# Attention values: keys of a head split in 128 and 37, four value passes in place of six

## Chip, cores and metric

The kernel runs on one NeuronCore of one Trainium2 chip. The metric is device time in microseconds (us) of one execution, of which the median over runs is quoted.

## What is computed

32 sequences of 165 tokens (36 image patches, a class token and 128 text tokens) of width 192 go through a patch embedding, an attention block and a feed-forward block of 8 experts, two of them chosen for each token. The part that the change is about is the attention:

```
q, k, v = split(layernorm(h) @ W_qkv + b_qkv)     # 8 heads of width 192
energy  = einsum('bhqd,bhkd->bhqk', q, k)         # 165 x 165 a head
attn    = softmax(energy, axis=-1) / sqrt(192)
out     = einsum('bhal,bhlv->bhav', attn, v)      # the value product
h       = h + out.reshape(b, n, 8 * 192) @ W_proj + b_proj
```

All of it is float32. The kernel reaches that with float32r operands: it keeps each one as a high part and a low part, and a product a x b is summed in PSUM from a_high x b_high, a_high x b_low and a_low x b_high.

## The kernel before, in words

There are three stages: the embedding and the splitting of the weights (about 85 us), the loop over the 32 sequences (to about 1770 us), and the experts. Each engine has its own program, written by hand, and they meet in semaphores. The stages before and after the loop are not touched.

**A turn of the loop** handles sequence i: attention and output product of i, routing of sequence i - 1, q, k and v products of i + 1. All engines follow `STEPS` (L35), s = 2 to 10. TensorE does in step s, in this order: `scores(s)` of head s (L1576 by way of `passes`), `probs_turn(s - 2)` (L1735), which transposes the probabilities of head s - 2 into the one PSUM bank for it, `pv(s - 3)` (L1745), the value product, and `v_product(s - 4)` for the next sequence. Then come the eight q and k products of the next sequence, the last v product and `project(1)`, half of the output product. Scores of heads 0 and 1 run at the end of the turn before. Nearly every matmul is issued by the helper `passes`, so all of them have the line L1576.

**The softmax of a head** goes over four engines: `maxes` on VectorE (L1317) takes the largest entry of a row, `exps` on ScalarE (L979) the exponentials and row sums, `invs` on VectorE (L1321) their reciprocals, `normed` on GpSimd (L787 to L791) multiplies the probabilities by them in place, `probs_turn` transposes, `probs_t_h` on ScalarE (L983) copies the high part into `pt2_h`, `probs_t_l` on VectorE (L1323) writes the low part `pt2_l`. GpSimd has other work between the heads, in program order: normed(0), normed(1), `ln2_scale`, normed(2), normed(3), `rms_scale`, normed(4), `ln1_start`, normed(5), `residual` (L779), normed(6), `ln1_apply` (L735, L736, twice each), normed(7), then ranking and four scatters. VectorE does in step s: `maxes(s)`, `invs(s - 1)`, `probs_t_l(s - 2)`, `o_low(s - 3)` (L1334, L1335), `v_low(s - 4)` (L1231), and in some steps norms or routing, among them `ln2_apply` (L1245) in step 3, which waits for `ln2_scale`. ScalarE does `probs_t_h(s - 2)`, `exps(s)`, `o_high(s - 3)` (L996, L997), `v_evac(s - 4)` (L964).

**The value product of a head.** The 165 keys are split in 83 and 82 (T0 and T1), and a row of `probs` has one more, zero column. `probs_turn` makes four transposes of 83 x 83: two halves of the queries, two of the keys. `pv` runs, for both halves of the keys, v_high x p_high, v_high x p_low and v_low x p_high. The head's 192 columns are cut in 128 and 64 (weights of 128 and of 64 columns), so a head takes 12 matmuls of 168 columns, each over 83 rows.

**The loads.** v goes through memory (`v_rows`), since a head's rows lie across its chunks: SyncE stores each chunk (`store_v`, L568) and loads the heads in two halves of four (`load_v`, L575): four DMAs of 288 KB, high and low part by two halves of the keys. Behind `load_v(i, 1)` on SyncE's queue stand `next_h`, `store_tokens`, the load of `h_res`, and, after waits for the loads, the stores of the next chunks.

At the start of the loop GpSimd clears the padding of the buffers (`pads`, L820 to L824), each piece with a wait before the next; VectorE, ScalarE and the first norm wait for the end of that.

## Time and profile before

| what | us |
|---|---|
| median of 3 runs | 2345.26 |
| lowest, highest | 2339.01, 2349.66 |
| the profiled execution, its time | 2338.04 |
| its span in the trace | 2335.8 |
| TensorE busy with matmuls | 2082.9 (89%) |
| VectorE, ScalarE, GpSimd busy | 1546.4, 1189.8, 1144.6 |
| value passes (three groups of 1024 at L1576), busy | 275.6 + 265.1 + 263.8 |
| `normed`, 256 operations at L791, busy | 187.5 |
| TensorE idle before the transposes of `probs_turn` | 64.9, of it 42.8 for `normed` |

Busy times of TensorE count a matmul from its start to its modelled end, and matmuls overlap in the pipeline; what one costs in a row of them is the distance from its start to the start of the next, which the timeline shows. PE is TensorE with its matmuls and PEld its weight loads, DVE is VectorE, ACT ScalarE, POOL GpSimd, SPq the queue of SyncE. Names are those of the program without buffer numbers, so pt_h is `pt2_h`.

### The profile page before, as it was taken

What the parts mean: (1) busy time and instruction counts of PE and PEld (TensorE: products, weight loads), DVE (VectorE), ACT (ScalarE), POOL (GpSimd) and SP (SyncE); (2) the same over time, 40 slices, a digit from 0 to 9 for tenths busy, and PEclk for the clock granted to TensorE, in tenths of its full rate; (3) what the DMA queues carried; (4) which work ended last, traced back from release to release, by engine and by line L of the source; (5) the groups of instructions that cost most, each with busy time, mean ns of one, the idle gap of its engine ahead of it and who ended that gap; (6) DMA issues with size and microseconds to landing.
All of it is one profiled execution on the core that took longest, in us unless ns stands there. A gap on an engine that the chain in (4) does not pass through costs nothing.

```text
span 2335.8 us, 58638 instructions
## 1 busy us (share of the span) xinstructions
PE 2082.9 (89%) x18574; PEld 1989.9 (85%) x18574; DVE 1546.4 (66%) x5133; ACT 1189.8 (51%) x3994; POOL 1144.6 (49%) x2150
## 2 busy tenths in 40 slices
PE   3578999999999999999999999999995789999997
PEld 3568999889899998989999899999995788888887
DVE  3445677777767777776777777767774566766663
ACT  3335555555555555555555555555552444444443
POOL 0122445445444544554454455445444376677767
PEclk9769999999999999999999999999997899999999
DMA  9476544454454445444444544444451333333322
GB/s 213 87 215 168 130 109 107 109 124 114 113 126 115 107 109 125 110 112 127 119 107 109 123 113 111 123 123 104 109 125 42 65 69 69 66 63 70 70 44 24
DMA packets 306781, 249.27 MB, mean 107 GB/s; under 512 B 86370, under 2 KB 299457, under 8 KB 306673
## 3 DMA queue, kind: packets, MB, share of 16 engines
q1 hardware_dynamic: 249660, 217.42, 37.2%
q0 software_dynamic: 41984, 19.26, 6.3%
q10 hardware_dynamic: 15093, 12.03, 1.9%
q8 instruction: 23, 0.38, 0.1%
q14 instruction: 21, 0.17, 0.0%
HBM read 121.53 MB, written 108.18 MB: 98 GB/s over the span
## 4 chain that ended last, share of the span: by engine, by line
issue 32%; PE 25%; POOL 18%; DVE 14%; ACT 6%; DMA 3%; POOLq 1%; ACTq 1%; SPq 0%; DVEq 0%
PE bank L1576 22%; POOL slot_rows L773 8%; POOL probs L791 3%; ACT probs L979 2%; DVE neg_max L1317 2%; DVE v_out L1231 1%; DVE zs L1498 1%; DVE o_l L1334 1%; DMA bias_raw<-in_L_attn_b_qkv 1%; DVE o_l L1335 1%; PE bank L1876 1%; POOL rs L717 1%; DVE z_row L1245 1%; PE bank L1741 1%; DVE zs L1497 1%
## 5 line engine op out<-in xcount | busy, mean ns | idle before, releaser
L791 POOL TENSOR_TENSOR probs<-probs,row_inv 83x330 f32<-83x330 f32 x256 | 187.5, 732 | 367.8 <-DVE row_inv L1321 363.2
L979 ACT ACTIVATE probs<-bank,neg_max 83x165 f32<-83x165 f32 x512 | 197.4, 390 | 273.0 <-DVE neg_max L1317 272.8
L1576 PE MATMUL bank<-pt_h,v_h 83*128 83x168 f32 (+1 forms) x1024 | 275.6, 271 | 0.0
L1576 PE MATMUL bank<-pt_l,v_h 83*128 83x168 f32 (+1 forms) x1024 | 265.1, 261 | 0.0
L1576 PE MATMUL bank<-pt_h,v_l 83*128 83x168 f32 (+1 forms) x1024 | 263.8, 261 | 0.0
L773 POOL DMA_INDIRECT slot_rows<-z_row,slot_i x128 | 220.3, 1721 | 40.3 <-issue 37.3
L872 POOL DMA_INDIRECT out_rows<-y_out,token_i x128 | 205.9, 1608 | 47.3 <-issue 39.2
L1576 PE MATMUL bank<-xt_l,wq_hb 128*128 128x166 f32 x768 | 212.6, 277 | 0.0
L1576 PE MATMUL bank<-xt_h,wq_h 128*128 128x166 f32 x768 | 211.0, 275 | 1.6 <-DVE o_l L1335 1.6
L1576 PE MATMUL bank<-xt_l,wq_h 128*128 128x166 f32 x768 | 211.1, 275 | 0.0
L1576 PE MATMUL bank<-xt_h,wq_l 128*128 128x166 f32 x768 | 210.8, 274 | 0.0
L1576 PE MATMUL bank<-xt_h,wq_hl 128*128 128x166 f32 x768 | 210.4, 274 | 0.0
L753 POOL TENSOR_TENSOR rt<-counts,base 83x16 f32<-83x16 f32 x32 | 7.0, 218 | 406.4 <-DVE r L1306 406.4
L964 ACT ACTIVATE v_out<-bank 96x384 fp32r<-96x384 f32 (+1 forms) x256 | 126.0, 493 | 139.6 <-PE bank L1576 130.9
L1334 DVE TENSOR_TENSOR o_l<-bank,o_h 128x84 fp32r<-128x84 f32 (+7 forms) x480 | 116.2, 242 | 110.8 <-ACT o_h L997 100.2
L1576 PE MATMUL bank<-zst_h,up_w 128*128 128x416 f32 x512 | 185.5, 362 | 2.6 <-DVE zst_l L1511 2.6
L1741 PE MATMUL bank<-ident,probs 83*83 83x83 f32 x1024 | 129.1, 249 | 64.9 <-POOL probs L791 42.8
L1741 PEld LDWEIGHTS bank<-ident,probs 83*83 83x83 f32 x1024 | 97.4, 154 | 104.7 <-issue 46.1
L1576 PE MATMUL bank<-zst_l,up_w 128*128 128x416 f32 x512 | 180.6, 353 | 0.0
L861 POOL TENSOR_TENSOR act_l<-act,act_h 128x416 fp32r<-128x416 f32 x128 | 149.1, 1496 | 58.9 <-ACT act_h L1095 58.7
L986 ACT CAST pt_h<-bank 83x332 fp32r<-83x332 f32 x256 | 111.2, 434 | 129.6 <-PE bank L1741 95.7
L1576 PEld LDWEIGHTS bank<-pt_h,v_h 83*128 83x128 f32 (+1 forms) x1024 | 170.8, 167 | 0.9
(248 smaller groups left out, 8211.1 us busy)
## 6 DMA issues: line engine op xcount, KB each, us to landing
v_rows<-v_out SPq DMA_DIRECT2D x128, 288.0 KB, 2.6
v_h<-v_rows SPq DMA_DIRECT2D x128, 288.0 KB, 3.9
v_l<-v_rows SPq DMA_DIRECT2D x128, 288.0 KB, 5.4
v_rows<-v_out SPq DMA_DIRECT2D x128, 240.0 KB, 3.0
q_h<-q_h SPq DMA_DIRECT2D x32, 330.0 KB, 3.5
slot_rows<-empty_row ACTq DMA_DIRECT2D x8, 1313.0 KB
zs_in<-slot_rows SPq DMA_DIRECT2D x32, 328.2 KB
up_raw<-in_L_ffn_w SPq DMA_DIRECT2D x8, 768.0 KB
```

The costliest lines, as they stand in the source:

```text
L717: step(nc.gpsimd.tensor_tensor(y, v, minus_half[0:T0, 0:2], ALU.pow))
L773: pool.indirect_dma_start(out=slot_rows, out_offset=bass.IndirectOffsetOnAxis(ap=slot_i[0:m, t, k:k + 1], axis=0), in_=z_row[0:m, t, :], i ...
L791: nc.gpsimd.tensor_tensor(p, p, row_inv[:, g, :].unsqueeze(2).to_broadcast([T0, 2, S]), ALU.mult).then_inc(probs_ready, 1)
L861: nc.gpsimd.tensor_tensor(act_l[:, c % 2, h, :], act[:, c % 2, h, :], act_h[:, c % 2, h, :].bitcast(F32), ALU.subtract).then_inc(act_low, 1)
L872: pool.indirect_dma_start(out=out, out_offset=bass.IndirectOffsetOnAxis(ap=token_i[:, c, t:t + 1], axis=0), in_=y_out[:, c % 2, t, :], in_ ...
L964: nc.scalar.activation(v_out[0:m, n % V_SLOTS, 0, :], src[0:m, 0:2 * D], ACT.Copy, scale=float(D) ** -0.5).then_inc(ring_act, 1)
L979: last = nc.scalar.activation(probs[:, g % 3, t, 0:S], src[:, t, 0:S], ACT.Exp, bias=neg_max[:, g, t:t + 1], accum_out=row_sum[:, g, t:t + 1])
L986: nc.scalar.copy(pt2_h[:, g % 2, :, 0:SP], src).then_inc(probs_t_high, 1)
L1317: nc.vector.tensor_reduce(neg_max[:, g, :].unsqueeze(2), src[:, :, 0:S], AXIS.X, ALU.max, negate=True).then_inc(max_ready, 1)
L1334: nc.vector.tensor_tensor(o_l[:, js, s_], main[:, i_, :], o_h[:, 0, js, s_].bitcast(F32), ALU.subtract)
L1576: last = nc.tensor.matmul(dst, lhs, rhs, start=start and n == 0, stop=stop and n == len(pairs) - 1)
L1741: last = nc.tensor.transpose(probs_t_bank[0:T0, kt * SP + t * T0:kt * SP + (t + 1) * T0], probs[:, g % 3, t, kt * T0:(kt + 1) * T0], ident ...
```

## The change

The keys of a head are split in 128 (`KEYS`) and a rest. The rest is laid out in groups of 42 rows (`REST`): 37 keys and five columns of `probs` that are zero.

- `probs` gets 170 columns. `normed` no longer works in place: it writes to a new buffer `probs_n` with 256 columns for each half of the queries: 128 for the first keys, then the rest three times (126 columns), and two that stay zero. That is two operations in place of one. `probs_n` has two buffers, so `normed(g)` also waits until head g - 2 is transposed.
- `probs_turn` still makes four transposes, of 83 queries x 128 columns.
- `probs_t_h` copies 128 rows in place of 83. `probs_t_l` is two operations: the low part of the first 128 keys to `pt2_l`, and, in place over the rest's high part, source + `low_rows` x high part. `low_rows` is -1 for rows 42 to 83 and 0 elsewhere, so the rest holds p_high (rows 0 to 41), p_low (42 to 83) and p_high again, all rounded to float32r.
- `v_rest` holds v_high, v_high and v_low of the rest below each other. One pass over it is all three products of the rest, so `pv` runs four passes in place of six, eight matmuls a head in place of twelve, each over 128 rows.
- `load_v` issues five DMAs in place of four: 128 rows of the high and the low part, and three of 42 rows. One of them has a semaphore of its own (`v_again`), for which SyncE and TensorE wait too.
- The pads gain `probs_n` and the last rows of `v_rest`; three operations make `low_rows`.

```diff
-        v_h = sa("v_h", [LOAD, HEADS, 2, D], F32R)
-        v_l = sa("v_l", [LOAD, HEADS, 2, D], F32R)
+        v_h = sa("v_h", [KEYS, HEADS, D], F32R)
+        v_l = sa("v_l", [KEYS, HEADS, D], F32R)
+        v_rest = sa("v_rest", [KEYS, HEADS, D], F32R)
...
-        probs = sa("probs", [T0, 3, 2, SP])
-        pt2_h = sa("pt2_h", [T0, 2, 2, QP], F32R)
-        pt2_l = sa("pt2_l", [T0, 2, 2, QP], F32R)
+        probs = sa("probs", [T0, 3, 2, KEYS + REST])
+        probs_n = sa("probs_n", [T0, 2, 2, 2 * KEYS])
+        pt2_h = sa("pt2_h", [KEYS, 2, 2, QP], F32R)
+        pt2_l = sa("pt2_l", [KEYS, 2, QP], F32R)
+        low_rows = sa("low_rows", [KEYS, 1])
...
+                heads = slice(HALF * t, HALF * t + HALF)
                 for a, dst in enumerate((v_h, v_l)):
-                    for kt in range(2):
-                        sp.dma_start(dst[:, HALF * t:HALF * t + HALF, kt, :].bitcast(F32),
-                                     head_rows(a, HALF * t, kt)).then_inc(v_loaded[t], 16)
+                    sp.dma_start(dst[:, heads, :].bitcast(F32), head_rows(a, HALF * t, 0, KEYS)).then_inc(v_loaded[t], 16)
+                for n, a in enumerate((0, 0, 1)):
+                    sp.dma_start(v_rest[REST * n:REST * n + REST, heads, :].bitcast(F32),
+                                 head_rows(a, HALF * t, KEYS, REST)).then_inc(v_again[t] if n == 1 else v_loaded[t], 16)
...
                 pool.wait_ge(inv_ready, i * HEADS + (g + 1))
-                p = probs[:, g % 3, :, 0:S]
-                nc.gpsimd.tensor_tensor(p, p, row_inv[:, g, :].unsqueeze(2).to_broadcast([T0, 2, S]), ALU.mult).then_inc(probs_ready, 1)
+                if g >= 2 or not (isinstance(i, int) and i == 0):
+                    pool.wait_ge(probs_t_full, i * HEADS + (g - 1))
+                inv = row_inv[:, g, :].unsqueeze(2)
+                rest = probs_n[:, g % 2, :, KEYS:KEYS + 3 * REST].rearrange("p t (n s) -> p t n s", n=3)
+                nc.gpsimd.tensor_tensor(probs_n[:, g % 2, :, 0:KEYS], probs[:, g % 3, :, 0:KEYS], inv.to_broadcast([T0, 2, KEYS]), ALU.mult)
+                nc.gpsimd.tensor_tensor(rest, probs[:, g % 3, :, KEYS:].unsqueeze(2).to_broadcast([T0, 2, 3, REST]),
+                                        inv.unsqueeze(3).to_broadcast([T0, 2, 3, REST]), ALU.mult).then_inc(probs_ready, 1)
...
-                src = probs_t_bank[0:T0, 0:2 * SP].rearrange("p (t s) -> p t s", t=2)
-                nc.vector.tensor_tensor(pt2_l[:, g % 2, :, 0:SP], src, pt2_h[:, g % 2, :, 0:SP].bitcast(F32), ALU.subtract).then_inc(probs_t_low, 1)
+                src = probs_t_bank[:, 0:2 * SP].rearrange("p (t s) -> p t s", t=2)
+                high, rest = pt2_h[:, g % 2, 0, 0:SP], pt2_h[:, g % 2, 1, 0:SP]
+                nc.vector.tensor_tensor(pt2_l[:, g % 2, 0:SP], src[:, 0], high.bitcast(F32), ALU.subtract)
+                nc.vector.scalar_tensor_tensor(rest, rest.bitcast(F32), low_rows[:], src[:, 1], ALU.mult, ALU.add).then_inc(probs_t_low, 1)
...
                 pe.wait_ge(v_loaded[g // HALF], i * 64 + 64)
+                pe.wait_ge(v_again[g // HALF], i * 16 + 16)
+                high, low, rest = pt2_h[:, g % 2, 0, :], pt2_l[:, g % 2, :], pt2_h[:, g % 2, 1, :]
                 for d0, d1, col in ((0, 128, 0), (128, D, QP)):
-                    pairs = []
-                    for kt in range(2):
-                        ph, pl = pt2_h[:, g % 2, kt, :], pt2_l[:, g % 2, kt, :]
-                        vh, vl = v_h[0:T0, g, kt, d0:d1], v_l[0:T0, g, kt, d0:d1]
-                        pairs += [(vh, ph), (vh, pl), (vl, ph)]
-                    last = passes(dst[0:d1 - d0, col:col + QP], pairs)
+                    vh, vl, vr = (v_[:, g, d0:d1] for v_ in (v_h, v_l, v_rest))
+                    last = passes(dst[0:d1 - d0, col:col + QP], [(vh, high), (vh, low), (vl, high), (vr, rest)])
```

On GpSimd, between normed(5) and the ranking of a turn (L779 is `residual`, L735 and L736 are `ln1_apply`), stood

```order
L791 TENSOR_TENSOR probs<-probs,row_inv 83x2x165 [waits inv_ready,pool_step]
L779 TENSOR_TENSOR h_res<-h_res,proj_bias 83x384 [waits res_loaded]
L791 TENSOR_TENSOR probs<-probs,row_inv 83x2x165 [waits inv_ready]
L735 TENSOR_SCALAR x_norm<-h_in,neg_mean,rs 83x192
L736 TENSOR_SCALAR x_norm<-h_in,neg_mean,rs 83x64
L735 TENSOR_SCALAR x_norm<-h_in,neg_mean,rs 83x192
L736 TENSOR_SCALAR x_norm<-h_in,neg_mean,rs 83x64
L791 TENSOR_TENSOR probs<-probs,row_inv 83x2x165 [waits inv_ready]
```

and now stand

```order
L803 TENSOR_TENSOR probs_n<-probs,row_inv 83x2x128 [waits probs_t_full,inv_ready,pool_step]
L804 TENSOR_TENSOR probs_n<-probs,row_inv 83x2x126
L788 TENSOR_TENSOR h_res<-h_res,proj_bias 83x384 [waits res_loaded]
L803 TENSOR_TENSOR probs_n<-probs,row_inv 83x2x128 [waits probs_t_full,inv_ready]
L804 TENSOR_TENSOR probs_n<-probs,row_inv 83x2x126
L744 TENSOR_SCALAR x_norm<-h_in,neg_mean,rs 83x192
L745 TENSOR_SCALAR x_norm<-h_in,neg_mean,rs 83x64
L744 TENSOR_SCALAR x_norm<-h_in,neg_mean,rs 83x192
L745 TENSOR_SCALAR x_norm<-h_in,neg_mean,rs 83x64
L803 TENSOR_TENSOR probs_n<-probs,row_inv 83x2x128 [waits probs_t_full,inv_ready]
L804 TENSOR_TENSOR probs_n<-probs,row_inv 83x2x126
```

The order of the pieces is the same; each `normed` is two operations and waits for one semaphore more. On TensorE, `probs_turn` and `pv` of a head (shapes are those of the output) were

```order
L1741 MATMUL bank<-ident,probs 83x83 [waits probs_ready,probs_t_low]
L1741 MATMUL bank<-ident,probs 83x83 x3
L1576 MATMUL bank<-pt_h,v_h 128x168 [waits v_loaded0,probs_t_low,ring_dve]
L1576 MATMUL bank<-pt_l,v_h 128x168
L1576 MATMUL bank<-pt_h,v_l 128x168
L1576 MATMUL bank<-pt_h,v_h 128x168
L1576 MATMUL bank<-pt_l,v_h 128x168
L1576 MATMUL bank<-pt_h,v_l 128x168
L1576 MATMUL bank<-pt_h,v_h 64x168
```

with five more of 64x168 behind them, and are now

```order
L1762 MATMUL bank<-ident,probs_n 128x83 [waits probs_ready,probs_t_low]
L1762 MATMUL bank<-ident,probs_n 128x83 x3
L1597 MATMUL bank<-pt_h,v_h 128x168 [waits v_loaded0,v_again0,probs_t_low,ring_dve]
L1597 MATMUL bank<-pt_l,v_h 128x168
L1597 MATMUL bank<-pt_h,v_l 128x168
L1597 MATMUL bank<-pt_h,v_rest 128x168
L1597 MATMUL bank<-pt_h,v_h 64x168
L1597 MATMUL bank<-pt_l,v_h 64x168
L1597 MATMUL bank<-pt_h,v_l 64x168
L1597 MATMUL bank<-pt_h,v_rest 64x168
```

Nothing moved past anything here; four of twelve matmuls are gone, and the transposes write 128 rows.

## Rows read from the trace of the kernel before

**Rows 1.** Windows: head steps of two turns, core, us, busy (count) by engine, PEclk, DMA

```profile
1027.80:1059.00 31.20, 29.45 (x291) 27.55 (x290) 22.09 (x98) 16.57 (x76) 14.88 (x39) 1.00 0.55 141
1079.00:1110.20 31.20, 29.44 (x291) 27.52 (x290) 22.09 (x98) 16.55 (x76) 14.88 (x39) 1.00 0.54 141
```

**Rows 2.** Who waited for whom on TensorE, one turn, 1009.47 to 1060.69

```profile
PE bank L1741 <- POOL probs L791: 1.4, 3, 0.6
...
PE bank L1741 <- DVE pt_l L1326: 0.3, 1, 0.3
```

**Rows 3.** Chain of waits, 1021 to 1062: start, us, what

```profile
1034.15 0.98 DVE z_row L1245 x2
...
1046.81 0.50 DVE neg_max L1317
...
1050.33 0.73 POOL probs L791
```

**Rows 4.** Timeline of TensorE: start, us, operation; pv(3), transposes, q products

```profile
1042.09 0.27 PE L1576 MATMUL bank<-pt_l,v_h 83*128 83x168 f32 x1
1042.20 0.27 PE L1576 MATMUL bank<-pt_h,v_l 83*128 83x168 f32 x1
...
1042.65 0.24 PE L1576 MATMUL bank<-pt_h,v_h 83*64 83x168 f32 x1
...
1043.04 0.24 PE L1576 MATMUL bank<-pt_h,v_l 83*64 83x168 f32 x1
...
1029.35 0.45 PE L1681 MATMUL bank<-ident,x_norm 83*128 83x83 f32 x4
...
1038.00 0.46 PE L1741 MATMUL bank<-ident,probs 83*83 83x83 f32 x4
...
1012.09 0.27 PE L1576 MATMUL bank<-xt_h,wq_h 128*128 128x166 f32 x1
1012.20 0.27 PE L1576 MATMUL bank<-xt_h,wq_l 128*128 128x166 f32 x1
```

**Rows 5.** Timeline of GpSimd in the steps: normed(0), (1), (5), (6), (7) and neighbours

```profile
1029.41 0.73 POOL L791 TENSOR_TENSOR probs<-probs,row_inv 83x330 f32<-83x330 f32 x1 [4.17 <-DVE row_inv L1321]
1030.70 0.73 POOL L791 TENSOR_TENSOR probs<-probs,row_inv 83x330 f32<-83x330 f32 x1 [0.57 <-DVE row_inv L1321]
...
1044.36 0.73 POOL L791 TENSOR_TENSOR probs<-probs,row_inv 83x330 f32<-83x330 f32 x1 [0.16 <-POOL rs L725]
1045.05 1.01 POOL L779 TENSOR_TENSOR h_res<-h_res,proj_bias 83x384 f32<-83x384 f32 x1
1047.45 0.73 POOL L791 TENSOR_TENSOR probs<-probs,row_inv 83x330 f32<-83x330 f32 x1 [1.39 <-DVE row_inv L1321]
...
1049.56 0.38 POOL L736 TENSOR_SCALAR x_norm<-h_in,neg_mean,rs 83x64 f32<-83x64 f32 x1
1050.33 0.73 POOL L791 TENSOR_TENSOR probs<-probs,row_inv 83x330 f32<-83x330 f32 x1 [0.39 <-DVE row_inv L1321]
```

**Rows 6.** Groups by line and shape, GpSimd: busy us, mean ns | idle before

```profile
L779 POOL TENSOR_TENSOR h_res<-h_res,proj_bias 83x384 f32<-83x384 f32 x32 | 32.2, 1007 | 0.0
...
L763 POOL TENSOR_TENSOR slot_of<-rt 83x16 f32<-83x16 f32 x64 | 14.0, 218 | 5.0
```

**Rows 7.** Timeline of VectorE: probs_t_l in step 6 and the idle time behind it

```profile
1043.74 0.48 DVE L1326 TENSOR_TENSOR pt_l<-bank,pt_h 83x332 fp32r<-83x332 f32 x1
1045.16 0.18 DVE L1334 TENSOR_TENSOR o_l<-bank,o_h 128x21 fp32r<-128x21 f32 x1 [0.94 <-ACT o_h L997]
```

**Rows 8.** Timeline of SyncE's queue: the load of heads 4 to 7

```profile
1031.69 1.00 SPq L575 DMA_DIRECT2D v_l<-v_rows  x2
```

**Rows 9.** Timelines at the start of the loop: a large pad, TensorE's first transposes

```profile
89.87 1.21 POOL L823 MEMSET o_l<- 128x1328 f32 x1
...
100.08 0.78 PE L1681 MATMUL bank<-ident,x_norm 83*128 83x83 f32 x4 [15.51 <-POOL x_norm L736]
```

**Rows 10.** Windows: head steps of the last turn, columns as in rows 1

```profile
1743.50:1763.70 20.20, 17.23 (x186) 16.14 (x185) 14.36 (x63) 12.33 (x60) 10.14 (x21) 1.00 0.62 156
```

More of the change, by code:

```diff
@@ L38 @@
 V_SLOTS = 3
+KEYS = 128
+REST = 42
 LN_EPS = 1e-5
@@ L334, in build @@
         v_loaded = [sem(f"v_loaded{n}") for n in range(2)]
+        v_again = [sem(f"v_again{n}") for n in range(2)]
         scores_full = sem("scores_full")
@@ L612, in turn @@
                     return
-                for loaded in v_loaded:
+                for loaded, again in zip(v_loaded, v_again):
                     sp.wait_ge(loaded, i * 64 + 64)
+                    sp.wait_ge(again, i * 16 + 16)
                 store_v(part, i, 0, 1, 2, 3)
@@ L820, in _ @@
             pads = [q_h[:, :, ROWS:], q_l[:, ROWS:], q_l1[:], o_l1[:], k_h[:, ROWS:], k_l[:, ROWS:], k_hl[:, ROWS:],
-                    xt_h[:], xt_l[:], xt_l1[0:64, :], base[:], z_row[:], pt2_h[:, :, :, SP:], pt2_l[:, :, :, SP:]]
+                    xt_h[:], xt_l[:], xt_l1[0:64, :], base[:], z_row[:], pt2_h[:, :, :, SP:], pt2_l[:, :, SP:], probs_n[:], v_rest[96:, :, :]]
             for p in pads:
                 step(nc.gpsimd.memset(p.bitcast(F32) if p.dtype == F32R else p, 0.0))
+            step(nc.gpsimd.memset(low_rows[:], -1.0))
+            step(nc.gpsimd.affine_select(out=low_rows[:], in_=low_rows[:], compare_op=ALU.is_ge, fill=0.0, base=-REST,
+                                         pattern=[[0, 1]], channel_multiplier=1))
+            step(nc.gpsimd.affine_select(out=low_rows[:], in_=low_rows[:], compare_op=ALU.is_gt, fill=0.0, base=2 * REST,
+                                         pattern=[[0, 1]], channel_multiplier=-1))
             step(nc.gpsimd.memset(xt_l1[64:128, :].bitcast(F32), 1.0))
@@ L1738, in probs_turn @@
                 pe.wait_ge(probs_ready, i * HEADS + (g + 1))
-                for kt in range(2):
+                for part in range(2):
                     for t in range(2):
-                        last = nc.tensor.transpose(probs_t_bank[0:T0, kt * SP + t * T0:kt * SP + (t + 1) * T0],
-                                                   probs[:, g % 3, t, kt * T0:(kt + 1) * T0], ident[0:T0, 0:T0])
+                        last = nc.tensor.transpose(probs_t_bank[:, part * SP + t * T0:part * SP + (t + 1) * T0],
+                                                   probs_n[:, g % 2, t, part * KEYS:(part + 1) * KEYS], ident[0:T0, 0:T0])
                 last.then_inc(probs_t_full, 1)
```

9 lines of the change are left out of this document (4 added, 5 removed).

## The prediction

> **What bounds the kernel now.** I read the pass over the sequences first: the page's 40 slices show TensorE at nine tenths nearly throughout, so I looked at one turn of the loop at a time. The turns repeat: the head steps of the next one, 51.2 us later, show the same busy times to 0.02 us [rows 1]. A turn has two parts, 31.2 us of head steps, in which TensorE is busy for 29.45 us, and 20 us of q and k products and the last output product, in which it has no wait for GpSimd at all. That looks like a kernel bound by TensorE, and six value passes look like the thing to cut. The second view, who waited for whom on TensorE, qualifies it: in one turn TensorE stands 1.4 us for `normed` (GpSimd, L791) and 0.3 us for `probs_t_l` (VectorE, L1326) [rows 2]. Both waits are at `probs_turn`.
>
> The third view is the chain of waits through a turn [rows 3, 5]. It does not run through TensorE in the head steps. It goes `normed(1)` at 1030.70, the small GpSimd operations of `ln2_scale` behind it, `ln2_apply` on VectorE at 1034.15, then VectorE and ScalarE handing over to each other (largest entry of a head, exp, `o_high`, `o_low`, `v_low`, the next largest entry, as at 1046.81), and ends in `normed(7)` at 1050.33, for which TensorE then waits. Call it the softmax chain. Only at both ends does it touch TensorE: it starts from the scores of heads 0 and 1, and it releases the transposes of head 7. So two paths of equal length run beside each other, and a shorter TensorE alone moves little.
>
> **The change, part by part.** *Value passes.* Back to back, a pass with a 128-column weight follows the last after 0.11 us (1042.09 to 1042.20), one with a 64-column weight after 0.08 us (0.39 us from the first to the last of six, 0.078) [rows 4]. A head had six of each and gets four, so 2 x 0.111 + 2 x 0.078 = 0.378 us less, 3.0 us a turn, 97 us over 32 turns if all of it counted. Contraction over 128 rows in place of 83 I cost at nothing: the q products, with 128 rows and the same 128 columns, also follow each other after 0.11 us [rows 4]. The turned value pieces of both kinds lie on TensorE, which is why the chain matters.
>
> *Transposes.* Four a head before and after, but they now turn 128 columns of `probs_n`, not 83. The nearest row is `xt`, which turns 128 columns of 83 rows: its four take 0.45 us, the four of `probs_turn` 0.46 us [rows 4]. I take 0. The other end is a weight load that bounds as in the value passes, 0.11 in place of 0.07, so 0.16 us a head; of it only head 7's would lie on the path, 5 us in all. The Trainium skill (TensorE: Matmul & The Clock Gate, LDWEIGHTS) gives a load a time by its columns alone, 107 ns for 128, by which the four would take 0.43 us from start to start and the sum be 5 us higher; the trace doesn't agree for transposes, and the row decides.
>
> *The scaling on GpSimd.* Before, one operation over 330 elements a row, 0.73 us [rows 5]. Now two, over 256 and 252, the second through a pattern of 2 x 3 x 42 that reads the rest three times. A 16-element operation of the same kind takes 0.218 us [rows 6], so the rate at L791 is (0.732 - 0.218) / 314 = 1.64 ns an element, and the two take 0.61 + 0.61 us, less 0.04 us by which an operation starts before the last is over (L779 starts at 1045.05 behind one of 0.73 us from 1044.36) [rows 5]. So 1.18 us, and D, the growth of one `normed`, is 0.45 us, 0.46 with a little for the new wait. Lower end: no fixed part at all, 508 / 330 x 0.732 = 1.13, D = 0.39. Upper end: the rate of `residual`, whose operands are both full, (1.007 - 0.218) / 368 = 2.14 ns [rows 6], 1.41 us and D = 0.68; should the short runs of 42 cost more, I put the end at 0.9. I take 0.46, since L791 has the same kinds of operands (one full, one repeated). [...] The new wait of `normed` for the transposes two heads back costs nothing: they are issued a whole step (3 us) earlier. What is queued behind `normed` on GpSimd is what matters: `ln2_scale`, `rms_scale`, `ln1_start`, `residual`, `ln1_apply`.
>
> *Where D lands.* `normed(0)` grows into the 0.57 us of idle before `normed(1)` [rows 5] and delays only its own transposes. `normed(1)` ends D later, so `ln2_scale`, `ln2_apply` and with them the softmax chain come D later (`normed(2)` stands right behind `ln2_scale` and ends 2 D later, and TensorE waits for it). The chain carries D to `normed(6)`, which starts at 1047.45 + D and ends 2 D late. Behind it stand the four `ln1_apply` operations, over at 1049.94, and 0.39 us of idle before `normed(7)` [rows 5]. So `normed(7)` ends late by 3 D - 0.39 = 0.99 us, or by 2 D = 0.92 us if VectorE's part ends last. On TensorE only the value passes of heads 6 and 7 stand between its transposes and the q products: 2 x 0.378 = 0.76 us is gained there. What is saved for heads 0 to 5 turns into a longer wait for `normed`: TensorE comes to each `probs_turn` earlier and stands. A turn thus changes by 0.99 - 0.76 = **+0.23 us**; the balance is at D = 0.38.
>
> *The rest.* `probs_t_l` is two operations of 166 columns in place of one of 332 (0.48 us): I put it at 0.06 us more, one more start, between 0 and 0.1. In the steps VectorE then idles 0.94 us for `o_high` [rows 7], which hides it; were that cover gone it would be 0.06 x 8 a turn. ScalarE's copy has the same columns. The value loads are five DMAs in place of four with the same bytes. SyncE's queue issues those of heads 4 to 7 by 1032.7 [rows 8]; behind them stand `next_h`, `store_tokens`, the load of `h_res` and, after the waits on `v_loaded` and now `v_again`, the store of v chunk 0, which is itself ready only two steps later. `pv(4)` reads the loads a step after `pv(3)`, which ran from 1042 on [rows 4]. One more issue of about 0.5 us [rows 8] is covered by that; cost nothing, with 1 us a turn as the other end if a small load lands late.
>
> *Once, at the start.* The pads gain a memset of 1024 columns and one of 1536; 1328 columns take 1.21 us [rows 9], so 0.93 + 1.40 us. The three operations of one column for `low_rows` I put at 0.6 us, from the 0.218 us of the 16-element one. TensorE waits 15.51 us for `x_norm`, behind all of these, so **+3 us** are on the path.
>
> *Sum.* 30 middle turns and the last one (the same mechanism without x products, where TensorE is busy 17.2 of 20.2 us [rows 10]) at 0.23 are +7 us; the first turn, where other waits dominate, 0; the start +3. So +10 us. The profiled execution took 2338.04 us and would take 2348. The median of the three runs is 7.2 us above it; I predict against the median, 2345.26 + 10 = **2355 us**. A measurement of this kernel tells about 0.5% (11.7 us) from no change, so my forecast lies just inside that line.
>
> **Rivals.** (1) *GpSimd is cheap, and the tail gains.* If D is below 0.38, the gain of the last two value products is larger than what the chain loses. At D = 0.2 it is 0.4 - 0.76 = -0.36 us a turn, with the start -8 us, 2337. Even at D = 0 the chain holds `normed(7)` where it is, so the gain ends at -0.76 x 31 + 3 = -21 us, 2324. For it: L791 already takes less an element than L779 [rows 6]. Against: even without a fixed part D is 0.39. 18 in 100. (2) *TensorE is the bound after all*, the 97 us come in full or half, 2250 to 2300. For it: TensorE is busy 94% of the steps [rows 1]. Against: the waits of rows 2 and the chain of rows 3, which a shorter TensorE does not touch. 3 in 100. (3) *GpSimd is dear.* At the rate of `residual`, D = 0.68, a turn costs 3 x 0.68 - 1.15 = +0.89 us, +31 us in all, 2376; at D = 0.9 it is +1.55 us, 2396. 24 in 100. [...] (4) *The clock falls*, since TensorE would be busy about 26.4 of 31.5 us. Against: in the last turn it was busy 85% and the clock stayed at 1.00 [rows 10]. If it fell in the steps, many microseconds a turn; 2 in 100. (5) *Value loads late*, up to +1 us a turn, 2388; 3 in 100. That the change doesn't do what it says: it takes 42 keys, not 37, of which five have probability zero; that costs nothing new.
>
> **How the numbers follow.** The forecast, D from 0.39 to 0.6, has 50 in 100; its own range is +0.02 to +0.65 us a turn, 2349 to 2368. The range from 2328 takes in most of rival 1, that to 2392 most of 3 and 5. Faster by over 0.5% (below 2333.5): rival 2 and 12 of rival 1, 0.15. Slower by over 0.5% (above 2357): 17 of the forecast's 50, and rivals 3, 4 and 5, 0.46. Within: the other 33 of the forecast and 6 of rival 1, 0.39.
>
> **What would show it.** The two operations of `normed` should last about 1.2 us together; value passes keep 0.11 and 0.08 us spacing and are eight a head; TensorE's wait for GpSimd at `probs_turn` should grow from 1.4 to some 4 us a turn and its busy time fall by about 3 us; a turn should last 51.4 us; GpSimd's first `x_norm` should start about 3 us later. A turn shorter than 51 us, or transposes of head 7 that don't wait for `normed(7)`, would prove me wrong; so would a wait that names a load.

## The result, and the profile after

The changed kernel takes **2373.32 us** (median of 4 runs, 2370.69 to 2374.62), the kernel before in the same rounds 2346.26 us (2339.01 to 2349.66): ratio **1.0118**, 95% interval 1.0092 to 1.0144. It is 27 us slower; 2355 was forecast, with a range of 2328 to 2392. The profiled execution took 2374.62 us, its span is 2372.9.

The page of the kernel after, engines and groups (busy us, mean ns of one | idle before it and what ended that):

```profile
PE 2013.8 (85%) x17550; PEld 1910.3 (81%) x17550; DVE 1612.1 (68%) x5389; ACT 1194.1 (50%) x3994; POOL 1260.3 (53%) x2411
...
L803 POOL TENSOR_TENSOR probs_n<-probs,row_inv 83x256 f32<-83x256 f32 x256 | 156.1, 610 | 313.4 <-DVE row_inv L1340 255.5
L1762 PE MATMUL bank<-ident,probs_n 83*128 83x83 f32 x1024 | 129.4, 251 | 169.6 <-POOL probs_n L804 135.8
...
L804 POOL TENSOR_TENSOR probs_n<-probs,row_inv 83x252 f32<-83x252 f32 x256 | 155.3, 607 | 0.0
```

TensorE has 1024 instructions fewer and is busy 69 us less (2082.9 before), and its transposes stand 135.8 us for GpSimd (42.8 before). What it was spared, and more, came back as waiting. The same for one turn of the loop, who waited for whom on TensorE, 1034.5 to 1086.65, to be held beside rows 2:

```profile
PE bank L1762 <- POOL probs_n L804: 4.6, 6, 1.1
...
PE bank L1762 <- DVE pt_h L1347: 0.4, 1, 0.4
```

Windows of the kernel after: two turns, the head steps of the second, and two stretches of 2 us in these. Columns as in rows 1:

```profile
1055.68:1107.83 52.15, 46.27 (x441) 43.65 (x439) 38.58 (x145) 29.11 (x107) 28.28 (x65) 1.00 0.43 113
1107.83:1160.01 52.18, 47.60 (x440) 45.07 (x438) 38.63 (x145) 29.24 (x107) 28.28 (x66) 0.97 0.43 113
...
1107.83:1139.03 31.20, 27.36 (x245) 25.14 (x242) 23.22 (x105) 17.11 (x77) 18.41 (x47) 0.95 0.50 139
...
1107.83:1109.83 2.00, 0.99 (x14) 0.86 (x12) 1.57 (x9) 1.15 (x6) 1.95 (x4) 1.00 0.34 79
...
1111.83:1113.83 2.00, 2.00 (x16) 2.00 (x16) 1.50 (x4) 1.21 (x6) 1.72 (x6) 0.50 1.01 249
```

A middle turn is 52.15 us long, from `normed(0)` to the next, where it was 51.20: **+0.95 us a turn**, 29 us over 31 turns. The start of the loop adds what follows (timelines of GpSimd's pads and of TensorE's first transposes, kernel after):

```profile
94.16 0.95 POOL L837 MEMSET probs_n<- 83x1024 f32 x1
95.17 1.38 POOL L837 MEMSET v_rest<- 32x1536 f32 x1
...
103.74 0.78 PE L1702 MATMUL bank<-ident,x_norm 83*128 83x83 f32 x4 [18.66 <-POOL x_norm L745]
```

TensorE's idle time ahead of `x_norm` was 15.51 us [rows 9], so +3.2. Turns and start make 32 us. The spans of the two traces are 37 us apart (2335.8 and 2372.9), the medians 27: the stretch up to the third turn differs by several microseconds from trace to trace of kernels whose work there is nearly the same (the third `normed(0)` is at 260.95 us in the kernel before as profiled, at 267.7 and 268.1 in two variants of it, `b_res` and `b_late` below), so the turns are the firm part of this account.

**Where the turn grew.** GpSimd's timeline of one turn of the kernel after, with `normed(0)`, (1), (2), (5), (6), (7) and what stands between the last three. Rows 5 is its counterpart:

```profile
1055.68 0.60 POOL L803 TENSOR_TENSOR probs_n<-probs,row_inv 83x256 f32<-83x256 f32 x1 [4.18 <-DVE row_inv L1340]
1056.25 0.60 POOL L804 TENSOR_TENSOR probs_n<-probs,row_inv 83x252 f32<-83x252 f32 x1
...
1057.46 0.61 POOL L804 TENSOR_TENSOR probs_n<-probs,row_inv 83x252 f32<-83x252 f32 x1
...
1060.70 0.61 POOL L803 TENSOR_TENSOR probs_n<-probs,row_inv 83x256 f32<-83x256 f32 x1
1061.27 0.62 POOL L804 TENSOR_TENSOR probs_n<-probs,row_inv 83x252 f32<-83x252 f32 x1
...
1072.89 1.00 POOL L788 TENSOR_TENSOR h_res<-h_res,proj_bias 83x384 f32<-83x384 f32 x1
1074.95 0.61 POOL L803 TENSOR_TENSOR probs_n<-probs,row_inv 83x256 f32<-83x256 f32 x1 [1.06 <-DVE row_inv L1340]
...
1077.46 0.38 POOL L745 TENSOR_SCALAR x_norm<-h_in,neg_mean,rs 83x64 f32<-83x64 f32 x1
1077.83 0.61 POOL L803 TENSOR_TENSOR probs_n<-probs,row_inv 83x256 f32<-83x256 f32 x1
1078.40 0.62 POOL L804 TENSOR_TENSOR probs_n<-probs,row_inv 83x252 f32<-83x252 f32 x1
```

And VectorE's, the same turn of the kernel after: `ln2_apply`, then the small operations of the routing that stand ahead of the largest entry of head 7 (L1286 is `rt[:, 0] = logits - r1[:, 0]`, two operands in SBUF, 16 elements a row):

```profile
1060.78 1.22 DVE L1264 TENSOR_SCALAR z_row<-h_mid,mean_var,rs 83x192 f32<-83x192 f32 x2 [0.48 <-POOL rs L734]
...
1072.94 0.16 DVE L1285 TENSOR_REDUCE r<-rt 83x2 f32<-83x16 f32 x1
...
1073.13 0.79 DVE L1286 TENSOR_TENSOR rt<-rt,r 83x16 f32<-83x16 f32 x1
1073.85 0.54 DVE L1250 SCALAR_TENSOR_TENSOR v_out<-bank,v_out 96x384 fp32r<-96x384 f32 x1
1074.31 0.48 DVE L1336 TENSOR_REDUCE neg_max<-bank 83x2 f32<-83x330 f32 x1
```

I count every time from the turn's `normed(0)` (1029.41 before, 1055.68 after) and read how late each place of the chain is:

| place | before | after | late by |
|---|---|---|---|
| `normed(1)` ends | 2.02 | 2.39 | 0.37 |
| `ln2_apply` starts (z_row) | 4.74 | 5.10 | 0.36 |
| `ln2_apply` ends | 5.72 | 6.32 | 0.60 |
| routing's subtraction starts | 16.82 | 17.45 | 0.63 |
| largest entry of head 7 starts | 17.40 | 18.63 | 1.23 |
| `normed(6)` starts | 18.04 | 19.27 | 1.23 |
| `normed(7)` ends | 21.65 | 23.34 | 1.69 |

So the delay is not carried along unchanged: it grows at two places of VectorE, by 0.24 us at z_row and by **0.6 us at the subtraction of 16 elements**. All operations of the subtraction's line, first in the kernel before, then after (count: min/median/max ns):

```profile
L1267 DVE TENSOR_TENSOR rt<-rt,r x32: 170/171/176, 226.7 to 1794.9; 83x16 f32<-83x16 f32 x32
```

```profile
L1286 DVE TENSOR_TENSOR rt<-rt,r x32: 170/794/811, 238.6 to 1832.8; 83x16 f32<-83x16 f32 x32
```

The two z_row operations of the turn, one by one, with `normed(2)` of the kernel before (GpSimd) ahead of them, then the two in the kernel after:

```profile
1033.97 0.73 POOL L791 TENSOR_TENSOR probs<-probs,row_inv 83x330 f32<-83x330 f32 x1
...
1034.15 0.67 DVE L1245 TENSOR_SCALAR z_row<-h_mid,mean_var,rs 83x192 f32<-83x192 f32 x1 [0.79 <-POOL rs L725]
...
1034.75 0.37 DVE L1245 TENSOR_SCALAR z_row<-h_mid,mean_var,rs 83x192 f32<-83x192 f32 x1
```

```profile
1060.78 0.65 DVE L1264 TENSOR_SCALAR z_row<-h_mid,mean_var,rs 83x192 f32<-83x192 f32 x1 [0.48 <-POOL rs L734]
...
1061.35 0.66 DVE L1264 TENSOR_SCALAR z_row<-h_mid,mean_var,rs 83x192 f32<-83x192 f32 x1
```

In the kernel before, `normed(2)` ran from 1033.97 to 1034.70: the first z_row began under it and took 0.67 us, the second began after it and took 0.37. Now `normed(2)` runs from 1060.70 to 1061.89, and both begin under one of its two operations. What the change added here is the hold of the second. Each held one ends 0.11 or 0.12 us after the GpSimd operation under which it began.

The subtraction ends at 1073.92, and GpSimd's `residual` (L788) at 1073.89. In the kernel before, `residual` ended at 1046.06 [rows 5] and the subtraction began at 1046.23. In the changed kernel GpSimd is late by more than VectorE at this point, and the one runs over the other. The chain of waits of the kernel after shows that place thus:

```profile
1072.33 0.60 POOL probs_n L804
1072.93 0.96 POOL h_res L788
1073.89 1.03 issue
```

It follows GpSimd and calls the rest issue; that VectorE sat in the middle of it, held, is seen only in VectorE's own timeline, as a duration and not as a wait.

What I took from there into the experiments was one theory with two parts: **(T)** `normed(7)` sets the turn, by D and by the four saved passes of heads 6 and 7 alone; and on top of it the longer GpSimd operations now run beside VectorE's, which are held to the end of the GpSimd operation. Rivals: **(R1)** TensorE is the bound after all and something else on it got dearer; **(R2)** the lateness is GpSimd's queue alone (its operations stand in the way of one another), not VectorE's.

### The profile page after: what moved, and what is told of

Its sections match the earlier page's. It is cut to its first block, busy times and chain, and to the rows that moved or that the text cites. A ratio compares the mean times of both kernels' runs of the same rounds, so it can differ in the third digit from the quotient of the medians.

```text
span 2372.9 us, 57676 instructions
## 1 busy us (share of the span) xinstructions
PE 2013.8 (85%) x17550; PEld 1910.3 (81%) x17550; DVE 1612.1 (68%) x5389; ACT 1194.1 (50%) x3994; POOL 1260.3 (53%) x2411
## 4 chain that ended last, share of the span: by engine, by line
PE 50%; POOL 21%; issue 15%; DVE 7%; DMA 4%; ACT 3%; POOLq 1%; SPq 0%; DVEq 0%; ACTq 0%
PE bank L1597 47%; POOL probs_n L804 6%; POOL probs_n L803 3%; POOL rs L726 2%; DVE zs L1519 1%; POOL tick L684 1%; POOL x_norm L744 1%; DMA bias_raw<-in_L_attn_b_qkv 1%; POOL h_res L788 1%; PE bank L1895 1%; DMA out_rows<-empty_row 1%; DVE k_hl L1242 1%; POOL x_norm L745 1%; PE bank L1762 1%; POOL rms L752 1%
## 5 line engine op out<-in xcount | busy, mean ns | idle before, releaser
L803 POOL TENSOR_TENSOR probs_n<-probs,row_inv 83x256 f32<-83x256 f32 x256 | 156.1, 610 | 313.4 <-DVE row_inv L1340 255.5
L1762 PE MATMUL bank<-ident,probs_n 83*128 83x83 f32 x1024 | 129.4, 251 | 169.6 <-POOL probs_n L804 135.8
L1762 PEld LDWEIGHTS bank<-ident,probs_n 83*128 83x128 f32 x1024 | 91.6, 145 | 216.7 <-issue 103.3
L1005 ACT CAST pt_h<-bank 128x332 fp32r<-128x332 f32 x256 | 112.1, 438 | 197.0 <-PE bank L1762 159.3
L1597 PE MATMUL bank<-down_h,act_h 128*104 128x192 f32 x512 | 139.3, 272 | 35.6 <-DVE y_out L1551 34.7
L1250 DVE SCALAR_TENSOR_TENSOR v_out<-bank,v_out 96x384 fp32r<-96x384 f32 (+1 forms) x256 | 139.1, 544 | 42.8 <-ACT v_out L983 39.7
L804 POOL TENSOR_TENSOR probs_n<-probs,row_inv 83x252 f32<-83x252 f32 x256 | 155.3, 607 | 0.0
L1597 PEld LDWEIGHTS bank<-xt_h,wq_h 128*128 128x128 f32 x768 | 149.6, 195 | 3.9 <-DVE o_l L1356 3.0
```

The lines of the kernel that those rows point to most:

```text
L803: nc.gpsimd.tensor_tensor(probs_n[:, g % 2, :, 0:KEYS], probs[:, g % 3, :, 0:KEYS], inv.to_broadcast([T0, 2, KEYS]), ALU.mult)
L804: nc.gpsimd.tensor_tensor(rest, probs[:, g % 3, :, KEYS:].unsqueeze(2).to_broadcast([T0, 2, 3, REST]), inv.unsqueeze(3).to_broadcast([T0, ...
L1005: nc.scalar.copy(pt2_h[:, g % 2, :, 0:SP], src).then_inc(probs_t_high, 1)
L1250: nc.vector.scalar_tensor_tensor(low, src[0:m, 0:2 * D], float(D) ** -0.5, high.bitcast(F32), ALU.mult, ALU.subtract).then_inc(ring_dve, 1)
L1597: last = nc.tensor.matmul(dst, lhs, rhs, start=start and n == 0, stop=stop and n == len(pairs) - 1)
L1762: last = nc.tensor.transpose(probs_t_bank[:, part * SP + t * T0:part * SP + (t + 1) * T0], probs_n[:, g % 2, t, part * KEYS:(part + 1) * K ...
```

## The experiments

Eleven kernels, each against the kernel before in the same rounds. "Turn" is a middle turn of the profiled execution, for b_four one whose granted clock was 1.00.

| kernel | median us (runs) | ratio, 95% interval | turn us |
|---|---|---|---|
| b_four | 2323.24 (2321.47 to 2324.25) | 0.9917 [0.9899, 0.9935] | 50.46 |
| a_six | 2397.15 (2393.92 to 2399.08) | 1.0229 [1.0209, 1.0249] | 52.91 |
| a_one | 2332.65 (2325.82 to 2335.88) | 0.9953 [0.9939, 0.9968] | 50.73 |
| a_res | 2357.52 (2351.33 to 2358.92) | 1.0066 [1.0049, 1.0083] | 51.57 |
| b_res | 2342.61 (2338.23 to 2347.92) | 0.9991 [0.9977, 1.0004] |  51.22 |
| a_split | 2359.09 (2354.47 to 2364.59) | 1.0061 [1.0039, 1.0082] | 51.66 |
| b_hold | 2361.7 (2357.25 to 2366.41) | 1.0080 [1.0060, 1.0101] |  51.79 |
| a_late | 2357.43 (2355.21 to 2363.0) | 1.0054 [1.0034, 1.0074] | 51.59 |
| b_late | 2343.01 (2339.9 to 2347.77) | 0.9998 [0.9985, 1.0011] |  51.23 |
| a_act | 2398.41 (2392.83 to 2399.36) | 1.0228 [1.0207, 1.0250] | 52.84 |
| a_act2 | 2422.55 (2420.42 to 2432.31) | 1.0348 [1.0323, 1.0372] | 53.18, 55.02 |

### What a value pass is worth: b_four and a_six

b_four is the kernel before with four of its six value passes; the low products of the keys from 83 on are left out:

```diff
-                    last = passes(dst[0:d1 - d0, col:col + QP], pairs)
+                    last = passes(dst[0:d1 - d0, col:col + QP], pairs[:4])
```

> The kernel before with four value passes: v_high x p_low and v_low x p_high of the second half of the keys are left out, so that part of the output is not computed. Theory (a softmax chain over GpSimd, VectorE and ScalarE sets when head 7 is transposed, and only the value passes behind it count): only heads 6 and 7 gain, 0.76 us a turn, some 23 us in all, 2323 us, and the wait of TensorE for the probabilities grows from 1.4 to about 3.5 us a turn. Rival (TensorE is the bound): 0.378 us x 8 a turn, 97 us in all, 2249 us. Rival (value passes lie off every path): no change, 2346 us.

a_six is the changed kernel with two of its passes made twice:

```diff
-                    last = passes(..., [(vh, high), (vh, low), (vl, high), (vr, rest)])
+                    last = passes(..., [(vh, high), (vh, low), (vl, high), (vh, low), (vl, high), (vr, rest)])
```

> The changed kernel with six value passes of 128 rows: two of the four are done twice, so the values come out of wrong products. All the rest of the change stays. Theory: back come only the 0.76 us a turn of heads 6 and 7, so 23 us above the changed kernel, about 2396 us, 50 us above the kernel before. Rival (TensorE is the bound): 97 us above the changed kernel, 2470 us.

Both came out as T says: 2323 us and +24 us over the changed kernel, where the passes alone are 97 us. The turn changes by -0.74 and +0.76 us, not by 3. That is b_four at a granted clock of 1.00; some of its turns have less and are longer, three of them here:

```profile
976.07:1026.53 50.46, 45.92 (x440) 43.57 (x439) 36.59 (x137) 28.72 (x107) 24.75 (x58) 1.00 0.48 116
1026.53:1077.17 50.64, 47.27 (x440) 45.10 (x439) 36.67 (x137) 28.89 (x107) 24.71 (x58) 0.97 0.46 117
520.34:571.78 51.44, 48.37 (x440) 46.42 (x439) 36.95 (x137) 29.41 (x107) 24.74 (x57) 0.93 0.47 115
```

In b_four the time that TensorE was spared is found as a wait at the same line (group of its transposes):

```profile
L1741 PE MATMUL bank<-ident,probs 83*83 83x83 f32 x1024 | 133.3, 255 | 119.6 <-POOL probs L791 95.2
```

95.2 us for GpSimd, 42.8 before. R1 is out, from both sides.

### What the scaling is worth: a_one

The second scaling operation writes the rest once (84 elements) and not three times, so the low products of the last 37 keys are missing:

```diff
-                rest = probs_n[:, g % 2, :, KEYS:KEYS + 3 * REST].rearrange("p t (n s) -> p t n s", n=3)
+                rest = probs_n[:, g % 2, :, KEYS:KEYS + REST]
...
```

> The changed kernel with the rest written once in place of three times: the second operation of the scaling has 84 elements in place of 252, the low products of the rest are missing from the output. Everything else is the same. Theory: the scaling takes 0.90 us in place of 1.18 (0.17 above the kernel before), the chain holds it twice, and residual no longer runs into VectorE's subtraction of the routing; a turn is 0.34 - 0.76 = -0.4 us against the kernel before, with 3 us at the start 2336 us. Rival (what costs is not the length of the scaling but the loads, the wider transposes or the split low part): the time stays near 2373 us.

2332.65 us: 41 us under the changed kernel, from 168 elements fewer a `normed`. That is 1.4 us a turn, more than 2 or 3 times the 0.28 us by which `normed` is shorter. The pair of z_row operations takes 0.95 us in place of 1.22 (0.98 in the kernel before), since the second is no longer held, and the subtraction fell from a mean of 722 to 224 ns; both lie on the chain. The addition to h_res does not leave the subtraction alone here, though I had expected that: the subtraction begins 0.20 us before the addition ends (1051.36, 1051.56) and is held for that rest only. The run cannot say by itself how much came from D and how much from these two; the next four can, for the subtraction.

### Is it the addition to h_res that holds VectorE: a_res, b_res, a_split, b_hold

a_res and b_res move `residual` behind `normed(7)`, in the changed kernel and in the kernel before:

```diff
-                residual(i)
                 normed(6, i)
...
                 normed(7, i)
+                residual(i)
```

> The changed kernel with residual (the addition of the projection's bias, 1.0 us on GpSimd) behind normed(7) in place of ahead of normed(6). Nothing else. Theory: in the changed kernel residual runs at the same time as VectorE's subtraction of the routing in step 6, which reads two operands from SBUF and is held until GpSimd is done, 0.79 us in place of 0.17; with residual away it takes 0.17 us again, normed(6) starts 0.6 us earlier, a turn is 0.6 us shorter, 19 us in all, 2355 us. Rival (residual only delays normed(6) on GpSimd's own queue, or VectorE is late for another reason): the subtraction's time is a coincidence, and the kernel stays within 3 us of 2373.

> Control of a_res: the kernel before, with GpSimd's addition to h_res moved from ahead of normed(6) to behind normed(7). Theory (the addition costs only where it overlaps VectorE's subtraction on rt, and in the kernel before it has ended before that subtraction starts, which takes 0.17 us there): within 5 us of the kernel before, some 2343 to 2348 us, and the subtraction stays at 0.17 us. Rival (the addition ahead of normed(6) costs GpSimd's time in the chain in either kernel, so that moving it gains about as much in both): 0.5 us a turn, 16 us, so about 2330 us.

a_split leaves it in its place and issues it as six operations of 64 elements:

```diff
-                nc.gpsimd.tensor_tensor(h_res[0:T0], h_res[0:T0], proj_bias[:].unsqueeze(1).to_broadcast([T0, 2, D]),
-                                        ALU.add).then_inc(res_biased, 1)
+                for n in range(6):
+                    t, c = n // 3, n % 3 * 64
+                    part = h_res[0:T0, t, c:c + 64]
+                    last = nc.gpsimd.tensor_tensor(part, part, proj_bias[:, c:c + 64], ALU.add)
+                last.then_inc(res_biased, 1)
```

> The changed kernel, with the addition to h_res in its old place but issued as six operations of 83x64 in place of one of 83x384. Theory (VectorE's subtraction on rt waits for the end of the one GpSimd operation that runs): it is held for 0.3 us at the most in place of 0.62 us, its mean falls from 0.72 to under 0.45 us, and the kernel to some 2360 us. Rival (the two engines share the way to SBUF's data in proportion, whatever the lengths of the operations, or the chain is late for another reason): the subtraction stays at 0.7 us and the kernel at 2373 us or more.

b_hold goes the other way: the kernel before, with half of `ln1_apply` moved ahead of `residual`, which thereby runs 0.9 us later:

```diff
+                if two_follow:
+                    ln1_apply(0)
                 residual(i)
                 normed(6, i)
                 if two_follow:
-                    for t in range(2):
-                        ln1_apply(t)
+                    ln1_apply(1)
```

> The kernel before, with the two operations on x_norm of the first token tile moved from ahead of normed(7) to ahead of the addition to h_res: the same work, but the addition then runs some 0.9 us later, from about 1045.9 to 1046.9 on the trace of before, over VectorE's subtraction on rt that starts at 1046.23. Theory (the two-input operation of VectorE is held to the end of the GpSimd operation, and it is on the chain): its mean goes from 0.17 to about 0.75 us as in the changed kernel, the turn grows by 0.6 us, the kernel by 18 us, to about 2362 us. Rival (the 0.79 us in the changed kernel is of its own layout, and GpSimd has 1.4 us to spare at this place of the kernel before): the subtraction stays at 0.17 us and the kernel at 2343 us.

All four as T says. Moving `residual` is worth 16 us in the changed kernel (12 by the two ratios, 0.58 us a turn by the traces) and nothing in the kernel before (0.9991 [0.9977, 1.0004]). Against R2 speaks also that GpSimd stood idle for 1.06 us between `residual` and `normed(6)` in the changed kernel: it was not its own queue that held `normed(6)` up. And b_hold, which has nothing of the change in it, is 17 us slower than the kernel before, 2361.7 for the 2362 expected. Its timelines, GpSimd and VectorE:

```profile
1061.81 0.99 POOL L779 TENSOR_TENSOR h_res<-h_res,proj_bias 83x384 f32<-83x384 f32 x1
1063.87 0.73 POOL L791 TENSOR_TENSOR probs<-probs,row_inv 83x330 f32<-83x330 f32 x1 [1.06 <-DVE row_inv L1322]
```

```profile
1061.92 0.16 DVE L1267 TENSOR_REDUCE r<-rt 83x2 f32<-83x16 f32 x1
...
1062.12 0.72 DVE L1268 TENSOR_TENSOR rt<-rt,r 83x16 f32<-83x16 f32 x1
```

The reduction, with one operand, runs in its usual 0.16 us while the addition is under way. The subtraction, with two, ends at 1062.84, 0.04 us after the addition (1062.80). GpSimd's queue is not what held `normed(6)` here either: it waited 1.06 us for VectorE. In a_split, where the six pieces run from 1061.80 to 1063.51 and the subtraction starts at 1062.04, under the first of them, its durations are

```profile
L1289 DVE TENSOR_TENSOR rt<-rt,r x32: 170/171/267, 235.8 to 1815.1; 83x16 f32<-83x16 f32 x32
```

though GpSimd is at the same work for 1.71 us, not 1.00. A sharing of the way in proportion would have slowed it. That it is hardly held at all, and not for the 0.3 us that I allowed, is the luck of the moment at which it starts, 0.08 us before the first piece ends:

```profile
1061.80 0.32 POOL L791 TENSOR_TENSOR h_res<-h_res,proj_bias 83x64 f32<-83x64 f32 x1
```

Held to 0.03 us after that end it would be over sooner than in its own 0.17 us, so the run shows the second piece not holding it, and does not show a short hold. I did not shift it. The six pieces cost GpSimd 0.7 us more, and there `normed(6)` starts right behind them, at 1063.47, where a_res has it wait for VectorE; a_split's turn is 0.09 us longer than a_res's. In b_res the moved addition meets another two-operand operation of VectorE, whose mean goes from 171 to 535 ns, off the chain and at no cost:

```profile
L1282 DVE TENSOR_TENSOR rt<-rt,expert_no 83x16 f32<-83x16 f32 x64 | 34.3, 535 | 2.2
```

### What is left of the loss: a_late, b_late

Both move `ln1_apply` behind `normed(7)` as well:

```diff
-                residual(i)
                 normed(6, i)
-                if two_follow:
-                    for t in range(2):
-                        ln1_apply(t)
                 normed(7, i)
+                residual(i)
+                if two_follow:
+                    for t in range(2):
+                        ln1_apply(t)
```

> The changed kernel with both the addition to h_res and the four operations on x_norm behind normed(7). Theory: beyond a_res (2357.5 us) it takes away that normed(7) starts only as the last x_norm ends (in the changed kernel with no idle time between them, before with 0.39 us): some 0.3 us a turn, so 2348 us. Rival (the x_norm operations hide behind VectorE's row_inv anyway, and later x_norm makes TensorE wait at the next turn's head): 2358 us or more.

> The kernel before with the addition to h_res and the four operations on x_norm behind normed(7). Theory: GpSimd had 0.39 us of idle time ahead of normed(7) there, so what is moved was hidden: within 5 us of the kernel before, 2340 to 2350 us. Rival (the operations on x_norm hold VectorE's work on the way to the last row_inv even in the kernel before): 0.3 us a turn faster, 2336 us.

b_late is as expected, a_late **missed**: 2357.4 us, the same as a_res. I had read, from a `normed(7)` that starts as the last x_norm ends, that x_norm holds it up. With x_norm out of the way it waits 1.71 us for VectorE's `row_inv` and starts 21.56 us after `normed(0)`, where in a_res it started 21.58 us after. GpSimd's queue and VectorE's chain end within 0.02 us of each other there, and taking one away shows the other. (TensorE did not wait for the later x_norm: the turn is 51.59 for 51.57 us.) What is left, 0.37 us a turn in a_res, is then the chain itself: `normed(7)` starts 0.66 us later than in the kernel before (21.58 against 20.92 us after `normed(0)`; 0.36 of it is the chain's late start, 0.24 z_row, both of whose operations are still held), it is 0.45 longer, and 0.76 comes off for the passes: 0.35.

### A version that should beat both: a_act, a_act2

If 84 elements make the kernel faster than before, ScalarE, busy half of the time, could write the three copies of the rest beside GpSimd. On top of a_res, GpSimd keeps the 83x256 operation, and a_act has

```diff
+            def rests(i, g):
+                a.wait_ge(inv_ready, i * HEADS + (g + 1))
+                for t in range(2):
+                    dst = probs_n[:, g % 2, t, KEYS:KEYS + 3 * REST].rearrange("p (n s) -> p n s", n=3)
+                    last = nc.scalar.activation(dst, probs[:, g % 3, t, KEYS:].unsqueeze(1).to_broadcast([T0, 3, REST]), ACT.Copy,
+                                                scale=row_inv[:, g, t:t + 1])
+                last.then_inc(rests_ready, 1)
...
                         probs_t_h(i, s - 2)
+                    if s <= HEADS:
+                        rests(i, s - 1)
                     if s < HEADS:
                         exps(i, s)
```

> The changed kernel with the addition to h_res behind normed(7), and with the second scaling operation (the last 37 keys, written three times) taken from GpSimd and done by ScalarE in two activations with row_inv as the scale, placed between the copy of the last head's transposed probabilities and the next exponentials; GpSimd keeps the 83x256 operation. Theory (the scaling on GpSimd is the term that decides): normed falls from 1.17 to 0.6 us, under the 0.73 us of before, and with four value passes the kernel goes below the 2323.2 us of b_four if ScalarE's added 0.5 us a head are hidden: about 2320 us. Rival (ScalarE waits for row_inv in the middle of its queue, and the exponentials and so VectorE's chain get late by 0.5 us a turn or more): 2340 us or more.

a_act2 has the same call behind `exps(i, s)`.

> As a_act, with ScalarE's two activations of a head placed behind the next head's exponentials instead of ahead of them. Theory (what ScalarE adds is best kept off the exponentials): about 2318 us, a little under a_act. Rival (the probabilities of a head are then ready later, after the next exponentials, 0.9 us, and TensorE waits for ScalarE instead of GpSimd): 2335 us or more.

Both **missed**, by 78 and 105 us; the rivals' times, stated as "or more", hold, and the losses are far larger than the bounds named. ScalarE's groups of a_act, and TensorE's transposes:

```profile
L1005 ACT ACTIVATE probs_n<-probs,row_inv 83x126 f32<-83x126 f32 x512 | 176.8, 394 | 151.7 <-DVE row_inv L1350 151.7
```

```profile
L1773 PE MATMUL bank<-ident,probs_n 83*128 83x83 f32 x1024 | 131.1, 255 | 158.6 <-ACT probs_n L1005 125.3 <-DVE pt_h L1357 29.4 <-POOL probs_n L803 2.0
```

Two activations of a head take 0.69 us together, where I had put 0.5, and ScalarE stands 151.7 us for `row_inv`, with the next exponentials behind it. TensorE's wait changed its name, from GpSimd to ScalarE. (In a_act2 it stands 176.2 us for ScalarE, and the clock takes a part as well: a turn at a granted clock of 1.00 takes 53.18 us, one at 0.91 takes 55.02.) What else holds ScalarE's part of the chain in these two was not taken apart. Half idle is no room when the half lies in the wrong places of a chain. No version that computes everything beats the kernel before.

## Why the prediction was right or wrong

**What held.** That the six passes are not the bound and that the 97 us would not come (rival 2): b_four and a_six. That a pass is worth only what heads 6 and 7 save, 0.76 us a turn: a_six measured 0.76, b_four 0.74. D: the pair takes 1.17 us, from 1055.68 to 1056.85, so D is 0.44 and not the 0.68 of rival 3, though the short runs of 42 were new (607 ns for 252 elements, 610 for 256 in one run). The transposes of 128 columns cost nothing: four take 0.48 us at 1062.04, 0.46 before [rows 4]. Timeline of TensorE in the kernel after:

```profile
1062.04 0.48 PE L1762 MATMUL bank<-ident,probs_n 83*128 83x83 f32 x4 [1.15 <-POOL probs_n L804]
...
1062.52 0.28 PE L1597 MATMUL bank<-pt_l,v_h 128*128 128x168 f32 x1
1062.63 0.28 PE L1597 MATMUL bank<-pt_h,v_l 128*128 128x168 f32 x1
...
1062.85 0.24 PE L1597 MATMUL bank<-pt_h,v_h 128*64 128x168 f32 x1
1062.93 0.24 PE L1597 MATMUL bank<-pt_l,v_h 128*64 128x168 f32 x1
```

The passes stand 0.11 and 0.08 us apart. No wait names a load of values. The wait at `probs_turn` is 4.6 us a turn (some 4 forecast), TensorE's busy time 2.4 us less (3 forecast), the start +3.2 (3).

**Wrong: the size of the term per turn, +0.23 forecast, +0.95 measured.** The step that failed is "the chain carries D to `normed(6)`, which starts at 1047.45 + D". It starts 1.23 us late, not 0.46. The chain started late by even a little less (0.36), but on its way VectorE's z_row lost 0.24 us and its subtraction 0.6, both held by GpSimd operations that had ended before they began in the kernel before (one of the two z_row operations was held there already). I had asked of every operation what it waits for, and of none what runs at the same time on the engine next to it. With the 1.23 us in place of D, the same working gives a `normed(7)` that ends 1.23 + 0.88 - 0.39 = 1.72 late (measured 1.69), and a turn of +0.96. Without the two holds `normed(7)` would end 0.83 to 0.88 late, an estimate from the same figures, and the turn grow by about 0.1. So of the 27 us, 12 to 18 are the addition over the subtraction (a_res by ratios, by medians and by turns; b_hold in reverse, 17 to 19), which is shown. For z_row's 0.24 us, some 7 us in all, the durations speak: an operation that begins under a part of `normed(2)` takes 0.65 to 0.67 us, one that does not 0.37, in the kernels before and after, and in a_act2, where GpSimd is done before it, all 64 take 368 to 375 ns. But no run changed it alone, so its price is read from the timeline and not shown by a run.

**Right for a reason that does not hold.** That the total lies inside the range is luck. It lies where rival 3 put it (2376), but rival 3's mechanism, a dear D, is not what happened: the time came about by another cause, which no rival named. The Trainium skill (GPSIMD Engine Reference, Performance versus the Vector engine) gives two-input operations 2.6 cycles an element, which at the 1.2 GHz that it states there is 2.17 ns by my estimate. `residual`, with two full operands, has 2.14 ns in the working of the prediction and agrees; `normed`, with one of its operands repeated, has 1.64 there, and the 1.17 us of the changed pair bear that out, so for it the trace does not agree.

**Rival 4 happened and cost almost nothing here.** The granted clock falls in the changed kernel: 8 of its 28 middle turns have 0.97, none of the 28 of the kernel before. In the second turn shown above it is 0.50, the lower level of 1.2 GHz, over 1111.83 to 1113.83, after a stretch from 1107.83 in which TensorE was busy 0.99 of 2.00 us. The same instructions then take 1.3 us more busy time (27.36 in the head steps, 26.04 in those of the turn before), but the turn is 52.18 in place of 52.15 us. That this is so because it falls where TensorE waits for the softmax chain anyway is argued from the place. (Of the eight, one took 52.48 us, the others 52.09 to 52.19, like the rest.) I had priced it at many microseconds a turn. It is not free in every kernel: in b_four, above, the turn at 0.93 is 0.98 us longer than the one at 1.00, and in a_act2 the one at 0.91 is 1.84 us longer.

## What to carry to other kernels

Before an operation is made longer or moved, list what the neighbour engine does in the same stretch, for each later operation on its queue too. A small operation with 170 ns can sit for 0.8 us, and it shows as its duration, not as a wait: compare min, median, max and mean of a line between two traces, and look at its operations one by one where the mean is far from the median (z_row in the kernel before: 372 and 520 ns, for one short and one held operation a turn). When the path that sets the time does not pass through the engine you relieve, only what stands behind the path's last hand-over counts; of eight heads here, two. And where an operation starts exactly as another ends, look at the second releaser before you move the first.

## What the hardware showed that I had not expected

- A VectorE operation with two operands in SBUF waited here for a GpSimd operation that had started before it: 83x16, 171 ns alone, 722 to 794 ns beside an addition of 1.0 us, and ended 0.03 and 0.04 us after that one in two kernels. With the addition in pieces of 0.3 us it is 171 ns again, where it starts 0.08 us before the end of one. VectorE's reduction of the same tile (0.16 us) was not held in b_hold. The Trainium skill (SBUF — State Buffer, SBUF: two separate sides) says that the port pair that VectorE and GpSimd share is taken by one of them for its whole instruction, "not a bandwidth split", and names VectorE operations with two SBUF inputs among those that need it; the rows here agree.
- A VectorE operation with one fp32 operand is held too (z_row, 83x192: 0.37 us alone, 0.65 to 0.67 us when it begins under an operation of `normed(2)`; it ends 0.11 or 0.12 us after that one).
- GpSimd's product with one full and one repeated operand: 256 elements in 610 ns, 252 in runs of 42 in 607 ns, 330 in 732 ns.
- ScalarE takes 394 ns for an activation of 126 elements with a scale from SBUF, 383 for one of 165 with a bias.
